# Two attention heads that take turns by two blocks, and masks by GpSimd from tile 4 on

**Trace summary.** One profiled execution on the slowest core, in us unless ns is written; L12 is line 12 of the kernel. 1 busy time (PEld: TensorE's weight loads), 2 busy tenths in 40 slices (PEclk: granted clock), 3 DMA queues, 4 the chain that ended last, 5 costly groups with the idle time before them and its releaser, 6 DMA issues. The chain is left out here.

```text
span 739.2 us, 16263 instructions
## 1 busy us (share of the span) xinstructions
PE 712.4 (96%) x6152; PEld 569.2 (77%) x6152; DVE 606.7 (82%) x1065; ACT 579.8 (78%) x891; POOL 149.3 (20%) x192
## 2 busy tenths in 40 slices
PE   7899999999999999999999999999998999999995
PEld 5667777778778777777777777777756899999985
DVE  4987898888889888988988988899755668778787
ACT  4799988989989998998998999998959755535131
POOL 2229861100200110010011011112240222222221
PEclk9999999999999999999999999999999999999998
DMA  9884328610271253037025003465500000000001
GB/s 304 292 199 130 133 104 203 91 17 1 59 200 16 59 155 61 1 75 197 3 58 171 16 16 84 103 144 114 115 2 0 1 1 2 1 29 1 29 1 58
DMA packets 91180, 60.03 MB, mean 81 GB/s; under 512 B 79072, under 2 KB 83424, under 8 KB 89056
## 3 DMA queue, kind: packets, MB, share of 16 engines
q1 hardware_dynamic: 89040, 58.47, 30.9%
q10 hardware_dynamic: 2064, 0.52, 0.4%
HBM read 25.43 MB, written 10.49 MB: 49 GB/s over the span
## 5 line engine op out<-in xcount | busy, mean ns | idle before, releaser
L674 PE MATMUL turn_ps<-ident,prob 128*128 128x128 f32 x2048 | 261.1, 273 | 0.0
L905 ACT ACTIVATE prob<-prob,neg_max 128x2048 f32<-128x2048 f32 x128 | 258.8, 2026 | 1.8 <-DVE neg_max L1101 1.8
L674 PEld LDWEIGHTS turn_ps<-ident,prob 128*128 128x128 f32 x2048 | 237.1, 141 | 26.1 <-issue 0.6
L913 ACT COPY pt<-turn_ps 128x512 f32<-128x512 f32 x392 | 211.7, 603 | 43.7 <-PE turn_ps L674 42.9
L656 PE MATMUL score_ps<-k_hl,q_hl 128*128 128x512 f32 x512 | 186.1, 445 | 8.0 <-DVE neg_max L1101 5.8
L1101 DVE CUSTOM_DVE_ANT_0 prob<-score_ps,mask,neg_max 128x1024 f32<-128x1024 f32 x128 | 164.4, 1284 | 34.7 <-PE score_ps L656 20.2
L1101 DVE CUSTOM_DVE_ANT_0 prob<-score_ps,mask 128x1024 f32<-128x1024 f32 x128 | 155.9, 1218 | 8.6 <-PE score_ps L656 8.3
L741 PE MATMUL o_ps<-pt,raw_v 128*32 128x256 f32 x2048 | 125.0, 382 | 1.1 <-DVE pt L1132 0.6
L656 PEld LDWEIGHTS score_ps<-k_hl,q_hl 128*128 128x128 f32 x512 | 77.8, 192 | 43.3 <-DVE neg_max L1101 29.5
L741 PEld LDWEIGHTS o_ps<-pt,raw_v 128*32 128x32 f32 x2048 | 59.2, 109 | 59.5 <-issue 24.7
L1132 DVE COPY pt<-turn_ps 128x512 f32<-128x512 f32 x120 | 78.4, 685 | 13.8 <-PE turn_ps L674 12.5
(11 more groups left out here) (130 smaller groups left out, 569.8 us busy)
## 6 DMA issues: line engine op xcount, KB each, us to landing
adj_in<-in_adj SPq DMA_DIRECT2D x12, 1024.0 KB, 5.8
mask_kept<-mask SPq DMA_DIRECT2D x16, 512.0 KB, 4.6
q_hl<-stage SPq DMA_DIRECT2D x52, 128.0 KB, 2.4
k_hl<-stage SPq DMA_DIRECT2D x52, 128.0 KB, 2.4
attn<-in_adj SPq DMA_DIRECT2D x4, 1024.0 KB, 9.0
x_raw<-in_x SPq DMA_DIRECT2D x1, 2048.0 KB, 9.4
raw_q<-in_x SPq DMA_DIRECT2D x6, 256.0 KB, 7.6
raw_k<-in_x SPq DMA_DIRECT2D x6, 256.0 KB, 7.5
```

The lines of the kernel that those rows point to most:

```text
L674: mm = pe.transpose(turn_ps[bank_of(s, u)][:, j * P:(j + 1) * P], prob[:, (s % 2) * QT + i, (g * TG + j) * P:(g * TG + j + 1) * P], ident[:])
L905: nc.scalar.activation(prob[:, slot, :], prob[:, slot, :], ACT.Exp, bias=neg_max[:, r, 1:2], scale=-1.0, accum_out=row_sum[:, r:r + 1]).th ...
L913: nc.scalar.copy(pt[:, g * TG:(g + 1) * TG, i * P:(i + 1) * P], turn_ps[bank_of(s, u)][:].rearrange("p (a b) -> p a b", a=TG)).then_inc(ac ...
```

**Starting point.**

| | before |
|---|---|
| time, median of 3 runs | 741.62 us (741.13 to 741.71) |
| the profiled execution's own time; its span | 740.89 us; 739.2 us |
| PE, DVE, ACT, POOL busy, share of the span | 96%, 82%, 78%, 20% |
| PE busy of 10 us, from 30, 40, 50, 60 us on | 9.41, 9.04, 9.56, 10.00 |
| PE busy of 10 us, from 90, 100, 110, 120 us on | 10.00, 9.16, 9.40, 10.00 |
| DVE busy of 10 us, from 20, 30, 40, 50 us on | 9.58, 9.55, 8.88, 5.89 |

**Computes.**

```python
def L0(x1, x2, v, adj):                       # 2048 nodes, 8 heads of 32 columns
    q, k, vv = heads(x1) * SCALE, heads(x2), heads(v)
    scores = jnp.einsum('hnd,hmd->hnm', q, k)
    scores = jnp.where(adj > 0, scores, NEG_FILL)      # the mask is the same for all heads
    attn = jax.nn.softmax(scores, axis=-1)
    return jnp.einsum('hnm,hmd->hnd', attn, vv).transpose(1, 0, 2).reshape(n, -1)
def L1(h, adj, W):                            # cosine attention with the same adj
    Wh = h @ W.T
    ...
    return jax.nn.softmax(sim_masked, axis=1) @ Wh
x = layernorm(x + L0(x, x2, v, adj))
x = layernorm(x + L1(x, adj, W))
```

**Patch.** The order of the blocks of heads 0 and 1 goes from 4, 4, 4, 4 to 2, 2, 2, 2 and then 4, 4. GpSimd makes the masks of tiles 4 to 7 besides those of tiles 8 to 12 and 14. The four loads of adj into the attn buffers are now two, and from tile 4 on two buffers alternate. Head 1 is prepared by TensorE and ScalarE while step 0 runs, second half first, and is replicated by DMA ahead of the load of tile 5. VectorE copies turned tiles from step 1 on (before from step 4 on).

```diff
-    BLOCKS = [(h, i) for h, i0 in ((0, 0), (1, 0), (0, 4), (1, 4)) for i in range(i0, i0 + 4)]
+    BLOCKS = [(h, i) for h, i0 in ((0, 0), (1, 0), (0, 2), (1, 2)) for i in range(i0, i0 + 2)]
+    BLOCKS += [(h, i) for h in range(2) for i in range(4, NB)]
...
-    PREP_STEPS = {1: (0, 1), 2: (11, 13)}
+    PREP_STEPS = {2: (11, 13)}
...
-    SCARCE = 4
+    SCARCE = 1
...
-        DVE_MASKS = tuple(range(8)) + (NT - 3, NT - 1)
-        POOL_MASKS = tuple(t for t in range(8, NT) if t not in DVE_MASKS)
+        DVE_MASKS = tuple(range(4)) + (NT - 3, NT - 1)
+        POOL_MASKS = tuple(t for t in range(4, NT) if t not in DVE_MASKS)
...
-            return t % 4 if t < 8 else t % 2
+            return t if t < 4 else t % 2
...
             def replicate(h, i):
-                sp.wait_ge(unit_emptied, unit("prep", PREP_STEPS[h][i])[1] + 1)
+                if h == 1:
+                    sp.wait_ge(next_staged, 4 if i == 0 else 2)
+                else:
+                    sp.wait_ge(unit_emptied, unit("prep", PREP_STEPS[h][i])[1] + 1)
...
             load_pair(2, vt_dram, v_in[0])
-            for t in range(4, 8):
+            load_adj(4)
+            replicate(1, 1)
+            replicate(1, 0)
+            for t in range(5, 8):
                 load_adj(t)
-            replicate(1, 0)
-            replicate(1, 1)
-            load_adj(8)
-            load_adj(9)
             load_qk(2)
...
-            for t in range(10, NT):
+            for t in range(8, NT):
                 load_adj(t)
...
-            pool.wait_ge(*mask_ready(7))
             for t in POOL_MASKS:
                 make_mask(t)
...
+            def turn_next(i):
+                pe.wait_ge(parts_made, 4 - 2 * i)
+                if i == 0:
+                    pe.wait_ge(next_staged, 2)
+                for t in range(8):
+                    bank = (turn_ps[2][:], wh_bank[3])[t // 4]
+                    mm = pe.transpose(bank[:, (t % 4) * P:(t % 4 + 1) * P].bitcast(F32R),
+                                      parts[i][:, t, :, :].rearrange("p a b -> p (a b)"), ident_r[:])
+                mm.then_inc(next_filled, 1)
...
-            for s, c in ((0, 2), (0, 3), (1, 0), (1, 1)):
-                scores(s, c, *unit("qk", s, c))
+            turn_next(1)
+            scores(0, 2, *unit("qk", 0, 2))
+            scores(0, 3, *unit("qk", 0, 3))
+            turn_next(0)
+            scores(1, 0, *unit("qk", 1, 0))
+            scores(1, 1, *unit("qk", 1, 1))
...
+            def take_next(i):
+                act.wait_ge(next_filled, 2 - i)
+                for h, bank in enumerate((turn_ps[2][:], wh_bank[3])):
+                    nc.scalar.copy(staging(1, i)[:, h * 512:(h + 1) * 512], bank).then_inc(next_staged, 1)
...
             for i in range(QT):
+                take_next(1 - i)
                 exp_tile(unit("qk", 0, 2 * i + 1)[1], 0, i)
```

More of the change, by code:

```diff
@@ L111, in units_of @@
         return [a for a in u if a[0] != "qk" or a[1] < STEPS]
-    UNITS = [("qk", 0, c) for c in range(SU)] + [("qk", 1, c) for c in range(SU)] + [("prep", 0), ("qk", 2, 0), ("qk", 2, 1)]
+    UNITS = [("qk", 0, c) for c in range(SU)] + [("qk", 1, c) for c in range(SU)] + [("qk", 2, 0), ("qk", 2, 1)]
     UNITS += [u for k in range(1, STEPS) for u in units_of(k)] + [("fin", STEPS)]
@@ L225, in build @@
         first_k, first_q, far_q = sem("first_k"), sem("first_q"), sem("far_q")
+        next_filled, next_staged = sem("next_filled"), sem("next_staged")
         const_made = sem("const_made")
@@ L308, in staging @@
         def staging(h, i):
-            return parts[0][:].rearrange("p a r d -> p (a r d)") if (h, i) == (1, 1) else stage[:]
+            return parts[1][:].rearrange("p a r d -> p (a r d)") if (h, i) == (1, 0) else stage[:]
         def stand(engine, passed):
@@ L537, in split @@
                 pool.wait_ge(*landed(k_in, h))
-                for i in range(2):
+                for i in (1, 0) if h == 1 else (0, 1):
                     srcs = [raw[b][n][:, i * (NT // 2):(i + 1) * (NT // 2), :] for n in range(2)]
@@ L542, in split @@
                         pool.wait_ge(first_filled, 4 if i == 0 else 2)
+                    elif h == 2:
+                        pool.wait_ge(next_filled, 2)
                     else:
@@ L547, in split @@
                         nc.gpsimd.tensor_scalar(dst[:, :, 2 * n, :], srcs[n], 1.0, 0.0, ALU.mult, ALU.add).then_inc(hi_made, 1)
-                    pool.wait_ge(hi_made, (h - 1) * 4 + i * 2 + 2)
+                    pool.wait_ge(hi_made, (h - 1) * 4 + (2 - i if h == 1 else i + 1) * 2)
                     for n in range(2):
@@ L670, in turn @@
                     pe.wait_ge(far_q, u + 1)
+                else:
+                    pe.wait_ge(next_staged, 4)
                 if g == 0:
@@ L764, in _ @@
                     scores(1, 2 + u // 2, *unit("qk", 1, 2 + u // 2))
-                if u == 5:
-                    prep(0, *unit("prep", 0), 2)
             scores(2, 0, *unit("qk", 2, 0))
@@ L1116, in prep @@
                 dve.wait_ge(unit_filled, n + 1)
[L1117 to L1120, removed]
+                dve.wait_ge(replicated, (h - 1) * 256 + i * 128)
                 nc.vector.tensor_copy(staging(h, i), score_ps[:, slot, :]).then_inc(unit_emptied, 1)
@@ L1185, in _ @@
                     mask_scores(s, 2 * i + 1)
-            prep(0)
             for u in range(TU):
```

**Outcome.** Slower: a run takes 1.2% more time than it did.

The changed kernel takes 750.06 us (median of 4 runs, 747.78 to 751.13) against 741.38 us before (median of 4, with one run more than the 741.62 us above): ratio 1.0119, 95% interval 1.0101 to 1.0136. It is slower by 8.7 us. The profiled execution is the shortest of the four (747.78 us, span 746.1 us).

The account below looks back on a forecast made before the run. VectorE, then TensorE, paced the kernel where the change acts; whether GpSimd keeps up with its masks was to decide. 741.6 + 5.0 (step 11 later) - 0.5 (queues catching up) = 746.1 us, 8 in 10 between 743.4 and 748.2 us.

Parts of the forecast that it names:

- the load of tile 5: GpSimd's chain: queued behind sixteen copies from about 18 to 28 us, 4.96 us to land, mask 5 starting near 33 us.
- The main cause: Step 11: GpSimd, with ten masks to make, ends tile 14's near 110 us, so the step starts about 5 us later.
- Giving back 0.5 us: After the stall at step 11: 0.5 us taken off the forecast for queues that catch up during the stall.
- The early start: Start of layer 0: first step perhaps about 1 us later, as step 2 waits for head 1's sixteen copies.
- The way to the other side: GpSimd's masks in time: 2.0 us idle and 0.88 us preparation return less 1 us, about 740 us; faster 0.07.

**Why the prediction was right in kind and too small.**

The prediction was 746.1 us, 743.4 to 748.2 us, slower; 750.06 us was measured, 8.7 us above the kernel before, outside the range.

**The main cause was named.** What made the changed kernel slower is the end of GpSimd's chain: mask 14, the last one it makes, was ready at 112.1 us, and the first scores of step 11, those of tile 14, waited for it. The prediction said that GpSimd, with ten masks of 8.0 us in place of six, would end mask 14 too late for step 11, and that TensorE would wait in order behind VectorE's reduction. The changed kernel's trace shows VectorE waiting 4.44 us for that mask and taking tile 14's scores at 112.13 us instead of 105.08 us. With only this deadline taken away (head 0 reads tile 12's mask for tile 14) the kernel took 743.61 us instead of 750.06 us, and layer 0 ended 2.41 us instead of 8.26 us later than before: about 6 of the 8.7 us. With the load of tile 5 put ahead of head 1's copies, which lets GpSimd end 2.9 us earlier, it took 747.07 us.

**The term that was mis-sized is the load of tile 5.** The prediction took 4.96 us for it, read where the DMA queue was quiet before (DMA share 0.29 from 90 to 100 us), and had mask 5 start near 33 us and mask 14 end near 110 us. The load was issued at 28.53 us, as foreseen (28 us), but mask 5 started at 35.33 us, 6.8 us after the issue: the load followed sixteen copies that were themselves still landing until 33.1 us, and the load of tile 6 was issued beside it at 31.9 us; no run tells the two apart. The trace of the kernel before had such a row: its load issued at 13.98 us, with another issued at 18.2 us beside it, took 8.7 us. Tile 4's mask was late as well (31.8 us instead of 28 to 29 us, its load took 10.0 us), but GpSimd then waited 3.49 us for tile 5's load, which therefore set the chain. The rest of it came as summed: 63.95 us for eight tiles, 4.91 us for the next load, 7.92 us for mask 14. So mask 14 ended at 112.1 us, and step 11's first scores came 7.05 us later, not 5.0 us.

**Giving back 0.5 us had the wrong sign.** The prediction took 0.5 us off for queues that catch up during the stall; in the trace 1.2 us were added behind it (8.26 us at the end of layer 0 against 7.05 us). TensorE came out of the 4.87 us of idle time at a lower granted clock, 0.62 on average from 113 to 119 us: twelve transposes took 2.76 us instead of 1.47 us. Scores, twelve transposes and scores took 4.31 us together (113.42 to 117.73 us), against 2.34 us (108.09 to 110.43 us) in the run without that wait. Part came back, because VectorE had by then caught up (TensorE's two waits for it there before, 0.49 and 0.37 us, are gone): the products of step 10, behind these scores, start 7.76 us later than before. Layer 0 ends 8.26 us later. The last 0.5 us come after 150 us and stand in the traces of all four experiments as well (0.5 to 0.7 us), so the wait for mask 14 did not make them; their cause is not known.

**The early start was mis-sized too, but hidden.** The prediction let the first step begin about 1 us later; TensorE waited 6.38 us for head 1's copies, and its first scores after the products of step 0 came 6.28 us later (38.70 against 32.42 us). The copies landed 5.0 to 6.0 us after their issue for q, against 2.4 us before. At the products of step 8 still 2.9 us of it were left (98.92 against 96.03 us). With only this wait taken away (steps 2 and 3 use head 0's q and k) the kernel took 750.33 us, no less than the 750.06 us: VectorE then waited 13.6 us for five masks. The early wait is a cost once the late mask is out of the way. In the two runs where VectorE did not wait for mask 14 (its deadline taken away; tile 5 loaded first) it was 5.32 and 8.41 us, 3.1 us apart, and the times were 3.5 us apart. It is the likely owner of most of the 2.7 us by which 743.61 us stands above the kernel before (740.94 us beside it): in that trace no mask was waited for, and 1.74 of the 2.41 us at the end of layer 0 were there at the products of step 10. No run took just that remainder away, so this last part is argued.

**The way to the other side did not open.** It asked for GpSimd's masks in time, and they were not. With neither the early wait nor any deadline of masks for head 0, the kernel was 7.4 us ahead of the kernel before at the products of step 10, so the reorder does free time; but it still took 743.03 us, since head 2's split also stands behind GpSimd's last mask (and a staging tile behind masks that this run had put later). What the order could bring with a GpSimd that keeps up stays open.

**What to carry to other kernels.**

When work goes from a busy engine to an idle one, lay out the idle engine's whole chain against the deadlines of its last item, not its first. Here GpSimd's share of the span was 20%, and it began 26 us earlier (23.68 against 50.03 us), but four more masks of 8 us are 32 us, and before the change its last one was ready only 2 us ahead of its use. GpSimd's chain had no pause between tiles 5 and 12 (63.95 us for eight masks), so a delay at its start was still there at its end: with the load of tile 5 ahead of the copies, tile 12's mask ended 3.9 us earlier (95.38 against 99.28 us) and tile 14's 2.9 us earlier. Latencies of loads should be read where the queue is as full as it will be.

**What the runs showed of the hardware.**

The landing times moved with the traffic more than expected. In the DMA view (operation, count, KB each, median us from issue to landing), from 13 to 35 us of the changed kernel:

```profile
adj_in<-in_adj SPq DMA_DIRECT2D x3, 1024.0 KB, 6.7
q_hl<-stage SPq DMA_DIRECT2D x4, 128.0 KB, 5.8
k_hl<-stage SPq DMA_DIRECT2D x4, 128.0 KB, 5.5
q_hl<-parts SPq DMA_DIRECT2D x4, 128.0 KB, 5.1
k_hl<-parts SPq DMA_DIRECT2D x4, 128.0 KB, 4.4
```

The same copies landed after 2.4 to 2.9 us before, where the DMA share was 0.51 from 30 to 40 us. The 1 MB loads took 10.0 us (tile 4's, issued at 13.61 us, ahead of the copies) and 6.7 us (tile 5's, behind them) here, against 4.8 us from 67 us on. The DMA share was 1.03 from 20 to 27 and from 27 to 33 us, so the DMA engines were full, and the issue (0.6 us each) was not the only limit. The Trainium skill, "DMA: Bandwidth & Descriptors", section "Queues, rings and completion order", says that each DMA engine takes descriptors in the order of the ring; the trace agrees: the first copy, issued at 17.52 us behind tile 4's load, landed 6.0 us later, at 23.5 us, when that load landed too (23.6 us).

After TensorE's idle 6.38 and 4.87 us its granted clock was 0.50 from 33 to 38 us, the lower level of 1.2 GHz, and 0.62 from 113 to 119 us, the lower level for most of it; from 119 to 125 us it was 1.00 (2.4 GHz). The Trainium skill, "TensorE: Matmul & The Clock Gate", Part 1, says of the gate that "the default state is throttled, and activity releases the throttle"; the trace agrees, since 32 products with v took 3.64 us behind the wait and 1.93 us later on. Behind the wait of 3.4 us in layer 1 the clock was lower in four of the six traces (six products in 2.8 to 2.9 us) and not in the other two (1.66 us).
